# Two transformer layers on one core: order of the second attention's first scores and last context, and order of two branch bodies

## The edit

The scores of tile 0 go behind the query product of tile 1 on TensorE. The last context goes ahead of the transposition of tile 5; the transpositions of tiles 6 and 7 go from behind the third chunk's product and from the middle of the fourth to the middle of the fourth and behind it. ScalarE and VectorE take their work on these tiles in a matching order. The two bodies of the second feed-forward change places in the list of TensorE.

```diff
--- before.py
+++ after.py
@@ -876,9 +876,11 @@
                 project1(s, 1)
                 if s >= 2:
                     context1(s - 2)
-                if s >= 1:
+                if s >= 2:
                     scores1(s - 1)
                 project1(s, 0)
+                if s == 1:
+                    scores1(0)
                 if s >= 3:
                     transpose_x(2, s - 3, 3)
                 project1(s, 2)
@@ -891,19 +893,19 @@
             def feed_forward1(w_lo):
                 gate_up(1, 0, w_lo)
                 gate_up(1, 1, w_lo)
+                context1(7)
                 transpose_x(2, 5, 4)
-                context1(7)
                 gate_up(1, 2, w_lo)
-                transpose_x(2, 6, 5)
-                gate_up(1, 3, w_lo, lambda: transpose_x(2, 7, 6))
+                gate_up(1, 3, w_lo, lambda: transpose_x(2, 6, 5))
+                transpose_x(2, 7, 6)
                 for k in range(4, len(GU1)):
                     gate_up(1, k, w_lo)
                 down(1, lambda t: None, w_lo)
 
+            with pe.If(lo_parts == 0):
+                feed_forward1(False)
             with pe.If(lo_parts != 0):
                 feed_forward1(True)
-            with pe.If(lo_parts == 0):
-                feed_forward1(False)
 
 
         @block.scalar
@@ -1099,9 +1101,9 @@
             hidden_hi(1, 0)
             normalise(6)
             hidden_hi(1, 1)
+            normalise(7)
+            silu(1, 2)
             x_hi(2 * TILES + 6, 5)
-            silu(1, 2)
-            normalise(7)
             hidden_hi(1, 2)
             x_hi(2 * TILES + 7, 6)
             for k in range(3, len(GU1)):
@@ -1414,14 +1416,14 @@
             turn_context(6)
             moments(2 * TILES + 5)
             turn_probs(7)
+            turn_context(7)
             hidden_product(1, 0)
-            turn_context(7)
             x_lo(2 * TILES + 5, 4)
             hidden_product(1, 1)
+            moments(2 * TILES + 6)
             hidden_lo(1, 0)
-            moments(2 * TILES + 6)
+            moments(2 * TILES + 7)
             hidden_lo(1, 1)
-            moments(2 * TILES + 7)
             x_lo(2 * TILES + 6, 5)
             hidden(1, 2)
             x_lo(2 * TILES + 7, 6)
```

## What the kernel has to compute

```python
q = (hidden_states @ wq.T + bq).reshape(B, S, H, D)      # S = 512, H = 32, D = 16
k = (hidden_states @ wk.T + bk).reshape(B, S, H, D)
v = (hidden_states @ wv.T + bv).reshape(B, S, H, D)
scores = jnp.einsum('bshd,bstd->bsht', q, k) / np.sqrt(D).astype(np.float32)
probs = jax.nn.softmax(scores, axis=-1)
context = jnp.einsum('bsht,bstd->bshd', probs, v).reshape(B, S, E)
...
gate = jnp.einsum('bsh,ih->bsi', x, gate_w) * gate_scale
up = jnp.einsum('bsh,ih->bsi', x, up_w) * up_scale
inter = jax.nn.silu(gate) * up
out = jnp.einsum('bsi,hi->bsh', inter, down_w) * down_scale
```

## Baseline

| | |
|---|---|
| median of 3 runs | 574.43 us (572.91 to 574.53) |
| the profiled execution | 575.31 us, span 573.3 us |
| PE busy | 549.3 us, 96% of the span |
| DVE busy | 312.9 us, 55% |
| ACT busy | 200.9 us, 35% |
| POOL busy | 328.4 us, 57% |
| mean granted clock of PE | 0.988 |

### One profiled run, no edit

The page is one execution under the profiler, slowest core; times in us unless marked ns, Lnnn a source line. Parts: engine busy times, 40 slices in busy tenths (PEclk is TensorE's granted clock), DMA queues, the critical chain, the costliest instruction groups (busy, mean ns, idle before and its releaser), DMA issues.

```text
span 573.3 us, 9060 instructions
## 1 busy us (share of the span) xinstructions
PE 549.3 (96%) x3575; PEld 437.1 (76%) x3576; DVE 312.9 (55%) x462; ACT 200.9 (35%) x342; POOL 328.4 (57%) x324
## 2 busy tenths in 40 slices
PE   9999989999999999999999997999996899999996
PEld 6766656788888888888888885888885678888884
DVE  5776746653554544330015678889996455544075
ACT  1477654232222222220000016668887243333000
POOL 2266401118996676576678684466565259977511
PEclk9999999999999999999999998999997999999998
DMA  8212100014446342112123124222230013322112
GB/s 281 106 55 57 38 1 2 1 35 170 145 152 196 112 127 70 43 45 67 38 77 91 54 93 100 67 57 57 65 86 20 1 37 95 106 74 66 47 55 91
DMA packets 24699, 44.12 MB, mean 77 GB/s; under 512 B 2513, under 2 KB 5842, under 8 KB 24658
## 3 DMA queue, kind: packets, MB, share of 16 engines
q1 hardware_dynamic: 20000, 34.44, 20.8%
q10 hardware_dynamic: 4658, 9.11, 4.8%
HBM read 37.25 MB, written 2.10 MB: 69 GB/s over the span
## 4 chain that ended last, share of the span: by engine, by line
PE 68%; issue 14%; POOL 12%; ACT 4%; DVE 2%; POOLq 0%; DVEq 0%; ACTq 0%
PE banks L498 20%; PE banks L500 19%; PE banks L502 14%; PE banks L609 3%; PE banks L567 2%; PE banks L589 2%; POOL z L375 2%; PE banks L516 2%; POOL ring L487 2%; POOL vs L382 2%; POOL cT L373 2%; POOL rstd L357 2%; POOL ring L483 1%; ACT vbd L1058 1%; PE banks L648 1%
## 5 line engine op out<-in xcount | busy, mean ns | idle before, releaser
L498 PE MATMUL banks<-xh,ring 128*128 128x512 f32 x400 | 159.1, 398 | 3.8 <-issue 3.4
L500 PE MATMUL banks<-xl,ring 128*128 128x512 f32 x400 | 157.2, 393 | 0.0
L487 POOL TENSOR_TENSOR ring<-raw,ring 128x512 fp32r<-128x512 f32 x75 | 100.2, 1336 | 5.9
L498 PEld LDWEIGHTS banks<-xh,ring 128*128 128x128 f32 x400 | 76.2, 190 | 20.5 <-issue 4.0
L500 PEld LDWEIGHTS banks<-xl,ring 128*128 128x128 f32 x400 | 76.1, 190 | 16.2 <-issue 0.5
L502 PE MATMUL banks<-xh,ring 128*128 128x512 f32 x224 | 87.2, 389 | 0.0
L483 POOL TENSOR_TENSOR ring<-raw,uscale 128x512 fp32r<-128x512 f32 x42 | 45.0, 1073 | 64.9 <-PE banks L502 51.7
L498 PE MATMUL banks<-ring,hid 128*128 128x512 f32 x184 | 71.8, 390 | 0.0
L502 PE MATMUL banks<-ring,hid 128*128 128x512 f32 x184 | 71.6, 389 | 0.0
L983 ACT CAST hid<-hf 128x512 fp32r<-128x512 f32 x46 | 28.5, 620 | 111.6 <-DVE hf L1240 74.8
L357 POOL TENSOR_TENSOR rstd<-mv,half 128x1 f32<-128x1 f32 x32 | 19.3, 603 | 80.4 <-DVE mv L1216 79.5
(11 more groups left out here) (138 smaller groups left out, 916.8 us busy)
## 6 DMA issues: line engine op xcount, KB each, us to landing
raw<-units SPq DMA_DIRECT2D x87, 256.0 KB, 2.7
scan<-units ACTq DMA_DIRECT2D x8, 1024.0 KB, 6.2
kbd<-kT SPq DMA_DIRECT2D x32, 128.0 KB, 2.4
x_tok<-x SPq DMA_DIRECT2D x1, 2048.0 KB, 10.7
out<-x_tok SPq DMA_DIRECT2D x8, 256.0 KB, 2.0
xT<-xT SPq DMA_DIRECT2D x4, 256.0 KB, 5.2
xT<-xT SPq DMA_DIRECT2D x2, 512.0 KB, 6.3
bias<-b SPq DMA_DIRECT2D x1, 768.0 KB, 4.0
```

The source lines that it names most:

```text
L487: nc.gpsimd.tensor_tensor(lo, w, hi.bitcast(F32), ALU.subtract).then_inc(w_ready, 1)
L498: nc.tensor.matmul(psum, sh, mh, start=first, stop=False)
L500: mm = nc.tensor.matmul(psum, sh, ml, start=False, stop=last and sl is None)
```

## A guess before measuring

TensorE was taken to bound the second attention, losing time only where it starts and ends. Terms 3.4 + 2.6 + 1.6 - 1.2 = 6.4 us of 574.4 gave 568.0 us, between 564.5 and 572.3.

## Measured

Change in run time: -1.2%.

| | before | after |
|---|---|---|
| median | 574.43 us | 567.06 us |
| lowest and highest of 5 runs | 570.45 to 575.96 us | 566.58 to 568.07 us |
| ratio, 95% interval | | 0.9883, 0.9848 to 0.9919 |
| the profiled execution, span | 575.31, 573.3 us | 566.98, 565.0 us |
| PE busy | 549.3 us, 96% | 545.0 us, 96% |

The kernel became 6.7 us faster by the ratio (4.7 to 8.7 us), 7.4 us by the medians. The two profiled executions are 8.3 us apart, so the traces show the same changes on a pair of executions that lies a little wider than the medians. The kernel before varies with the clock it is granted: of 26 more executions of it, the six with a mean granted clock of 0.993 took 570.8 to 571.6 us, and the six with 0.983 to 0.985 took 575.5 to 577.2 us.

The account below looks back on a forecast made before the run.

Parts of the forecast that it names:

- the gain at the branch: Ahead of the second feed-forward's first gate product: pause of 3.41 us down to about 0.8, 2.6 gained; slow clock behind, 1.6.
- the early queries: Start of the second attention: wait saves 2.7 us, held clock 1.7, late value blocks take back 1.0; 3.4 us gained.
- 1.2 us set aside for a clock that would fall near the end: Ahead of the fifth gate product: a clock falling in the new wait of about 4 us costs 1.2 us.
- The new order of the last tiles: Last tiles: waits of 2.34 and 1.55 us nearly vanish, about 4 us appear at the fifth gate product; gives nothing.
- The slow case: Whole kernel: it ends slower, at 576.5 us, if three things hold; chance of slower 0.04.
- three conditions: First body pays the same pause; wait at fifth gate product brings 2.6 us of half clock; early queries only delay first context.
- the waiting contexts: Second attention, in the slower outcome: the earlier queries only make the first context wait; no separate size given.

## Afterwards

### Why the prediction was right, and where its steps missed

The forecast was 568.0 us; the kernel took 567.06 where it had taken 574.43 (ratio 0.9883, 0.9848 to 0.9919). The direction and the size came out, the size partly by luck: the gain at the branch came 2.2 us larger than forecast and that of the early queries 2.0 us smaller, and these two misses cancelled. A third, 1.2 us set aside for a clock that would fall near the end and didn't in the trace, was left over.

**The main cause is the branch.** Two versions of the second feed-forward stand one behind the other in TensorE's list, and the second one ran, so TensorE had to jump over the first. It stood still for 3.41 us there, and then worked at half clock: the gate and up products of its first two chunks took 10.13 us at a granted clock down to 0.50, where they take 7.49 in the changed kernel. With only the bodies exchanged the first gate product followed the last matmul with no gap at a granted clock of 1.00, what follows these products started 6.3 us earlier, net of a shift of 0.17 that was there already, and the kernel took 569.37 us for 574.53. In the changed kernel the same place gives 3.73 for the pause and 2.64 for the products, 6.4 us.

**The size of that gain was the term that was too small.** The prediction left 0.8 us of the pause and counted on 1.6 of the 2.6 us of the slow clock, 4.2 in all; it was 6.4. The body that comes first costs nothing that the trace shows, and the clock came back whole. The jump over the other body isn't gone: it now stands behind TensorE's last matmul, which began at 558.99 and took 0.39, while the other engines work on for 5.6 us more, and no work of TensorE is left for it to delay. That standing still brings the half clock without a jump was tested: with the whole change in place and a wait of 3.86 us for VectorE put ahead of the first gate product, the granted clock fell to 0.50 again, the products of the first two chunks took 10.31 us, and the kernel took 573.52 us. At the last context this trace was 6.5 us behind that of the changed kernel, 3.65 of it for the pause and 2.82 for the slower products. But the clock doesn't always fall: three of the ten executions kept a mean granted clock of 0.997 and took 571.9 us, 2.0 less than the traced one. So the pause, there in both traces with the jump, is the surer part of the branch's cost, and the half clock the part that varies. The page "TensorE: Matmul & The Clock Gate" of the Trainium skill, Part 1, says that the clock has a half and a full rate and that being throttled is the default, which activity lifts. The traces agree, with 0.50 behind these pauses and 1.00 where TensorE went on working.

Why the jump takes so long was argued, not shown. The page "Runtime: NRT & Kernel Launch" of the Trainium skill, section "Instruction fetch mechanics", says that a taken branch to a target outside of what is prefetched stalls for a fetch. The pauses of 3.41 us in the kernel before and 3.64 us with only the queries made early, both with the jump, and none in the four traces where the body that runs comes first and no wait was added, agree with it; no run here separates the fetch from the rest of the jump.

**The early queries were the step that failed.** Making the second tile's query product ahead of the first scores was to gain 3.4 us at the first scores, and the prediction carried all of it to the end of the kernel. Up to the first context that held: 3.2 us, with a wait of 0.74 there. But it read from TensorE's unbroken work in the second attention that TensorE alone sets the pace. In fact two things ran at nearly the same pace. TensorE needs 11.7 us a tile (contexts at 385.69 and 397.39 before). A round through the other engines needs 12.07 us (GpSimd's value bias at 383.14 and 395.21 after): ScalarE copies the values out of PSUM, GpSimd adds the bias to the copy, VectorE turns them and goes on to its softmax, ScalarE takes exponentials, lays value blocks and copies the next values. First two contexts before, then two value biases after:

```profile
385.69 1.15 PE L774 MATMUL banks<-vbd,prT 128*32 128x68 f32 x64
...
397.39 1.15 PE L774 MATMUL banks<-vbd,prT 128*32 128x68 f32 x64
```

```profile
383.14 1.29 POOL L382 TENSOR_TENSOR vs<-vs,bias_v 128x512 f32<-128x512 f32 x1 [3.31 <-ACT vs L1070]
...
395.21 1.30 POOL L382 TENSOR_TENSOR vs<-vs,bias_v 128x512 f32<-128x512 f32 x1 [3.29 <-ACT vs L1070]
```

Before, TensorE's late start hid that the round was the slower one. Started earlier, TensorE ran into it: six waits of 2.4 us in all for the transposed probabilities, and 1.4 us left at the seventh context. With the early queries alone it was the same, 3.2 us at the first context and 1.3 at the seventh, and the kernel took 572.72 us. With 15 of 16 value biases left out, which shortens GpSimd's part from 1.29 to 0.26 us, five of the six waits vanished, and from the second tile's key product to that context TensorE took 3.3 us less. So the round runs through GpSimd's bias; its other parts are read from the timeline.

**The new order of the last tiles** was forecast to trade its waits evenly, with about 4 us of new wait at the fifth gate product and 1.2 lost to a falling clock. The even trade held (0.08 us between before and after) and so did the place and the cause of the new wait, the low part of the last tile. It was 2.77 us and not 4, and the clock didn't fall in the changed kernel's trace, so the 1.2 were not lost. That was luck too: the same wait of 2.75 us was followed by half clock in both other traces that have it. Put on top of the exchange the new order gives somewhat more: with the old order put back alone the trace shows 15.05 us for the stretch in place of 14.19, and the kernel took 567.70 us. With a full clock ahead of it, the old order held VectorE's turn of the last context behind a product that waited for its SiLU. The times alone, 567.70 and 567.06, don't settle these 0.6 us. The slow case was put at 576.5 us, but its one named cost, 2.6 us on 574.4, gives 577.0. Of its three conditions only the waiting contexts came, and only in part.

The sum in the traces: 0.63 us ahead of the changed part, 1.37 from the queries, 6.37 from the branch, 0.08 from the last tiles, less 0.15 at the end: 8.3, the distance of the two spans. The medians are 7.4 apart.

### What to carry to other kernels

Where code picks between two long bodies at run time, put the one that will run first: falling into a body cost nothing here, jumping over one cost a pause of 3.4 us, and a stretch at half clock behind it. Here nothing follows the two bodies in TensorE's list; no run shows what the jump over the second one costs where work follows it. When a wait at the start of a pipeline is removed, look for a slower round through the other engines: compare its period with the engine's own time for a stage (12.07 against 11.7 us here), because an unbroken row of busy time doesn't say that the others could follow faster. And count a pause of TensorE by what comes behind it too: in three traces 3.4 to 3.9 us of standing still were followed by 1.5 to 2.8 us of slower matmuls. What such a stretch costs depends on what waits behind it: with the last transpositions in their old order, the last came 4.05 us after the one before it in all four traces, at full clock with a wait of 1.55 us in between, or at half clock with none.

### What was not expected of the hardware

The same wait isn't always followed by the same clock, between kernels or between executions of one kernel. In the changed kernel 2.77 us ahead of the fifth gate product were followed by full clock (matmuls 0.23 us apart from the second one on), while 2.75 us at the same place were followed by matmuls 0.43 us apart in both other kernels that have this wait, the one with the added pause and the one with the shorter bias. A wait of 2.34 us for tile 6 was followed by full clock in the kernel before, one of 2.33 us at the same place by matmuls 0.43 us apart with only the queries early. And the half clock behind the jump lasted differently: the two gate products took 10.13 us in the kernel before and 8.94 us with only the queries early (436.19 to 445.13), against 7.49 at full clock.
